# Attention of a fused eight-core block: another order of each engine's calls, an fp32 output product, and the first weights split during the mixture

**Profile.** How to read it: one execution, slowest core, us unless ns; L and a number is a source line. 1 busy time by engine, 2 the same in 40 slices (tenths; PEclk the granted TensorE clock), 3 DMA queues, 4 the chain that set the end, 5 groups by cost and what they waited for, 6 DMA issues and landing times. The chain is left out here.

```text
span 710.0 us, 10097 instructions; the slowest of 8 cores (705.3 to 710.0 us)
## 1 busy us (share of the span) xinstructions
PE 620.3 (87%) x3307; PEld 401.5 (57%) x3307; DVE 508.7 (72%) x838; ACT 439.5 (62%) x1059; POOL 398.2 (56%) x376
## 2 busy tenths in 40 slices
PE   5899999889888987789999969888988789899977
PEld 3577787323233332467788646656666456666655
DVE  2887877589967998488798676658665447565655
ACT  4477777575527552647777656854585646754765
POOL 1579998267705773258999744555453044514532
PEclk9899999888999799999999999989999999999999
DMA  6920000200000000300000050000000000000000
GB/s 158 334 69 0 1 2 0 81 0 1 1 0 0 0 1 0 120 1 0 2 1 0 1 211 28 1 2 0 1 2 2 19 1 1 3 1 0 2 2 16
DMA packets 4308, 18.92 MB, mean 27 GB/s; under 512 B 1312, under 2 KB 1952, under 8 KB 2848
## 3 DMA queue, kind: packets, MB, share of 16 engines
q1 hardware_dynamic: 4256, 18.27, 7.9%
HBM read 18.01 MB, written 0.26 MB: 26 GB/s over the span
## 5 line engine op out<-in xcount | busy, mean ns | idle before, releaser
L583 POOL TENSOR_TENSOR hlm<-hm,hhm 128x512 fp32r<-128x512 f32 x90 | 123.4, 1371 | 2.7 <-ACT hhm L540 2.6
L533 ACT ACTIVATE sgm<-banks 128x512 f32<-128x512 f32 x92 | 54.9, 597 | 51.4 <-PE banks L458 51.2
L917 POOL TENSOR_TENSOR dBu_mamba<-dtu_mamba,Bs_mamba 128x1024 f32<-128x1024 f32 x30 | 70.4, 2350 | 25.0 <-ACT Bs_mamba L817 22.0
L454 PE MATMUL banks<-xhm,wghm 128*128 128x512 f32 x184 | 75.8, 412 | 9.1 <-DVEq L308 6.8
L312 DVE TENSOR_TENSOR gum<-banks,sgm 128x512 f32<-128x512 f32 x88 | 60.6, 688 | 25.4 <-ACT sgm L533 25.0
L458 PE MATMUL banks<-xlm,wghm 128*128 128x512 f32 x184 | 74.6, 405 | 0.0
L455 PE MATMUL banks<-xhm,wglm 128*128 128x512 f32 x184 | 74.1, 403 | 0.0
L932 DVE TENSOR_TENSOR_SCAN hs_mamba<-banks,dBu_mamba 128x1024 f32<-128x1024 f32 x32 | 72.9, 2282 | 0.6 <-ACT banks L836 0.4
L777 PE MATMUL banks<-ffn_raw,ident 128*128 128x512 f32 x128 | 70.1, 677 | 0.0
L320 DVE TENSOR_TENSOR hm<-banks,gum 128x512 f32<-128x512 f32 x88 | 59.7, 682 | 8.2 <-POOL hlm L583 5.5
L540 ACT ACTIVATE hhm<-hm 128x512 fp32r<-128x512 f32 x92 | 57.5, 625 | 9.7 <-DVE hm L320 7.0
(11 more groups left out here) (266 smaller groups left out, 1532.3 us busy)
## 6 DMA issues: line engine op xcount, KB each, us to landing
expert_raw<-in_experts SPq DMA_DIRECT2D x7, 1152.0 KB, 15.8
ffn_raw<-in_ffn SPq DMA_DIRECT2D x2, 2069.0 KB, 8.3
rot<-in_consts SPq DMA_DIRECT2D x2, 1024.0 KB, 6.8
mamba_w<-in_mamba SPq DMA_DIRECT2D x2, 696.0 KB, 6.5
expert_raw<-in_experts SPq DMA_DIRECT2D x2, 192.0 KB, 4.5
expert_raw<-in_experts SPq DMA_DIRECT2D x1, 384.0 KB, 5.9
cell_w<-in_cell SPq DMA_DIRECT2D x1, 321.5 KB, 2.8
X<-in_x SPq DMA_DIRECT2D x1, 256.0 KB, 2.6
```

The costliest lines, as they stand in the source:

```text
L454: pe.matmul(ps[:, bank, :], lhsT=wgh[:, s, at:at + P], rhs=xh[:, :], start=True, stop=False)
L533: act.activation(sg[:, q % 2, :], ps[:, 2 + q % 2, :], ACT.Silu).then_inc(silu.sem, 1)
L583: pool.tensor_tensor(hl[:, j % RING, :], h[:, j % HRING, :], hh[:, j % RING, :].bitcast(F32), ALU.subtract).then_inc(low.sem, 1)
L917: pool.tensor_tensor(dBu[:, slot, :, :], dtu[:, :, :], Bs[:, slot, :].unsqueeze(1).to_broadcast([P, HALF, T]), ALU.mult).then_inc(driven.s ...
```

**Starting point.**

| | before |
|---|---|
| measured times | 710.62, 715.34, 748.22 us (median 715.34) |
| the profiled execution | 711.8 us, span 710.0 us on its slowest core |
| spans of the eight cores | 705.3 to 710.0 us |
| busy of the span | PE 620.3 us, DVE 508.7 us, ACT 439.5 us, POOL 398.2 us |
| second mixture ends, attention of f3 begins | about 406.6 and 414.5 us |
| attention of the first layer of f3 | 414.5 to 468.6 us |
| attention of the last layer of f5 | about 639.7 to 693.7 us |

**Task.**

```python
x = x + 0.5 * moe(norm(x))                  # 64 experts, 8 of them weighted per token
x = x + mamba2layers(norm(x))
x = x + 0.5 * moe(norm(x))                  # "m2"
x = x + 0.5 * local_attention_2layers(norm(x))   # "f3"
x = x + gated_recurrence(norm(x))
x = x + 0.5 * local_attention_2layers(norm(x))   # "f5"

# one attention layer (8 heads of 64, windows of 64 keys and the window before)
h = shift_token(x); q, k, v = split(h @ wqkv)
q, k = rotary(l2norm(q) * qs), rotary(l2norm(k) * ksc)
o = softmax(mask(q @ k.T * 8)) @ v          # per window of 64
x = x + o @ wo
h = layernorm(shift_token(x)) @ w1 + b1; a, g = split(h)
x = x + (a * gelu(g)) @ w2 + b2
```

**Modification.** In the layer normalisation ahead of f3, ACT and DVE no longer carry all of the split: the high parts of the first weights are made by ACT during the second mixture, behind the calls of four of its steps, and the third low piece is POOL's. The output weights wo are no longer among the split ones; they are used as they are in one fp32 product for each pair. The heads' output is copied once, by DVE, where ACT made a high and DVE a low part. Value copies are dealt two to ACT and six to DVE (four and four before), and each half of the turned probabilities has an engine of its own choosing. A turn is one half at a time, a rotation and a maximum are each cut in two calls, and the lists of all engines are in another order. The rows that only rename or re-wire semaphores are left out.

```diff
+FIRST_SPLIT = [26, 30, 34, 38]
+VALUES_BY = {"act": [2, 5], "dve": [1, 0, 3, 4, 6, 7]}
+TURNED_BY = {"act": [(0, 0), (1, 1), (3, 0), (3, 1)], "dve": [(0, 1), (1, 0), (2, 0), (2, 1)]}
+HEADS_BY = {"act": [], "dve": [0, 1, 2, 3]}
-FFN_PACK = offsets([("wq", 512), ("wqr", 512), ("wk", 512), ("wkr", 512), ("wv", 512), ("wo", 512), ("w1", 2 * HID),
-                    ("w2", 3 * P), ("b1", 6), ("ln_g", 1), ("ln_b", 1), ("b2", 1),
+FFN_PACK = offsets([("wq", 512), ("wqr", 512), ("wk", 512), ("wkr", 512), ("wv", 512), ("w1", 2 * HID),
+                    ("w2", 3 * P), ("wo", 512), ("b1", 6), ("ln_g", 1), ("ln_b", 1), ("b2", 1),
...
# layer_norm_phase, scalar
-            if first is not None:
-                first.high(act, (0, 1))
...
-            if first is not None:
-                first.high(act, (2, 3))
+        if first is not None:
+            @block.gpsimd
+            def _(pool):
+                first.low(pool, (2,))
# layer_norm_phase, vector, at its end
-            if first is not None:
-                first.low(dve, (2,))
# moe_phase, scalar, at the end of a step
+                    if first is not None and q in FIRST_SPLIT:
+                        first.high(act, (FIRST_SPLIT.index(q),))
# attention_phase, tensor
-                    pe.wait_ge(oh.sem, oh.at(p + 1))
-                    pe.matmul(ps[:, SUM, :], lhsT=h[:, c], rhs=oTh[:, p, :], start=(p == 0), stop=False)
-                    pe.matmul(ps[:, SUM, :], lhsT=l[:, c], rhs=oTh[:, p, :], start=False, stop=False)
-                    pe.wait_ge(ol.sem, ol.at(p + 1))
-                    last = pe.matmul(ps[:, SUM, :], lhsT=h[:, c], rhs=oTl[:, p, :], start=False, stop=(p == LAST))
+                    heads_copied(pe, p)
+                    last = pe.matmul(ps[:, SUM, :], lhsT=wo[:, c], rhs=oT[:, p, :], start=(p == 0),
+                                     stop=(p == LAST))
# attention_phase, tensor: the order from the seventh value product on
                 values(6)
+                project(3, 1)
+                q_norm(2)
                 values(7)
-                project(2, 0)
-                q_norm(2)
-                scores(1)
-                turn(0)
-                project(3, 1)
-                weigh(0)
                 k_norm(3)
                 project(3, 0)
+                turn(0, 0)
                 scores(2)
-                turn(1)
+                turn(0, 1)
                 q_norm(3)
+                turn(1, 0)
+                weigh(0)
+                scores(3)
+                turn(1, 1)
+                turn(2, 0)
                 weigh(1)
-                scores(3)
                 out_product(0)
-                turn(2)
+                turn(2, 1)
+                turn(3, 0)
+                weigh(2)
+                turn(3, 1)
                 out_product(1)
-                weigh(2)
-                turn(3)
                 weigh(3)
                 out_product(2)
                 out_product(3)
# attention_phase, vector
-                def low_o(p):
-
-                    dve.wait_ge(oh.sem, oh.at(p + 1))
-                    dve.tensor_tensor(oTl[:, p, :], ps[:, OUT, :], oTh[:, p, :].bitcast(F32),
-                                      ALU.subtract).then_inc(ol.sem, 1)
+                def copy_o(p):
+
+                    dve.wait_ge(pv.sem, pv.at(p + 1))
+                    dve.tensor_copy(oT[:, p, :], ps[:, OUT, :]).then_inc(ocb.sem, 1)
...
```

More of the change, by code:

```diff
@@ L225, in moe_schedule, with moe_phase @@
     return steps + [(None, [k]) for k in range(j, CHUNKS)]
-def moe_phase(pr, tag, load=None):
+def moe_phase(pr, tag, load=None, first=None):
     nc, ps, X, XN = pr.nc, pr.psum, pr.X, pr.XN
@@ L1147, in both @@
     def both(name):
-        return pr.ffn_high[:, layer, o[name][0]:o[name][1]], pr.ffn_low[:, layer, o[name][0]:o[name][1]]
+        return pr.ffn_high[layer][:, o[name][0]:o[name][1]], pr.ffn_low[layer][:, o[name][0]:o[name][1]]
     def part(name):
@@ L1183, in high @@
             c = FFN_PIECES[k]
-            act.activation(pr.ffn_high[:, 0, c], pr.ffn_raw[:, c], ACT.Copy).then_inc(self.w_high.sem, 1)
+            act.activation(pr.ffn_high[0][:, c], pr.ffn_raw[:, c], ACT.Copy).then_inc(self.w_high.sem, 1)
     def low(self, engine, pieces):
@@ L1190, in low @@
             engine.wait_ge(self.w_high.sem, self.w_high.at(k + 1))
-            engine.tensor_tensor(pr.ffn_low[:, 0, c], pr.ffn_raw[:, c], pr.ffn_high[:, 0, c].bitcast(F32),
+            engine.tensor_tensor(pr.ffn_low[0][:, c], pr.ffn_raw[:, c], pr.ffn_high[0][:, c].bitcast(F32),
                                  ALU.subtract).then_inc(self.w_low.sem, 1)
@@ L1210, in attention_phase @@
     both, part = ffn_weights(pr, layer)
-    rot = pr.rot[:, layer, :, :]
+    rot, wo = pr.rot[:, layer, :, :], part("wo")
     ctx = ExitStack()
@@ L1249, in attention_phase @@
         vp = pr.step("f_v_proj", NW)
-        va = pr.step("f_v_even", NW // 2)
-        vb = pr.step("f_v_odd", NW // 2)
+        va = pr.step("f_v_by_act", len(VALUES_BY["act"]))
+        vb = pr.step("f_v_by_dve", len(VALUES_BY["dve"]))
         sim = pr.step("f_sim", PAIRS)
@@ L1258, in attention_phase @@
         turned = pr.step("f_turned", HEADS)
-        pta = pr.step("f_turned_copied_a", PAIRS)
-        ptb = pr.step("f_turned_copied_b", PAIRS)
+        pta = pr.step("f_turned_by_act", len(TURNED_BY["act"]))
+        ptb = pr.step("f_turned_by_dve", len(TURNED_BY["dve"]))
         pv = pr.step("f_pv", PAIRS)
-        oh = pr.step("f_o_high", PAIRS)
-        ol = pr.step("f_o_low", PAIRS)
+        oca = pr.step("f_o_by_act", len(HEADS_BY["act"]))
+        ocb = pr.step("f_o_by_dve", len(HEADS_BY["dve"]))
         wod = pr.step("out_projected", 1)
@@ L1274, in unit, with wait_copied, values_copied, turned_copied @@
             return 2 * p + (0 if isk else 1)
+        def wait_copied(engine, by, name, a, b):
+            order, step = (by["act"], a) if name in by["act"] else (by["dve"], b)
+            engine.wait_ge(step.sem, step.at(order.index(name) + 1))
+        def values_copied(engine, w):
+            wait_copied(engine, VALUES_BY, w, va, vb)
+        def turned_copied(engine, p, a):
+            wait_copied(engine, TURNED_BY, (p, a), pta, ptb)
+        def heads_copied(engine, p):
+            wait_copied(engine, HEADS_BY, p, oca, ocb)
         def three_passes(pe, out, w, x, start, stop):
@@ L1332, in values @@
                     if before:
-                        copied = va if before[-1] % 2 == 0 else vb
-                        pe.wait_ge(copied.sem, copied.at(before[-1] // 2 + 1))
+                        values_copied(pe, before[-1])
                     c = slice(w * WIN, (w + 2) * WIN)
@@ L1361, in scores, with turn, weigh @@
                     last.then_inc(sim.sem, 1)
-                def turn(p):
-                    for a in range(2):
[L1367 to L1382, removed]
+                def turn(p, a):
+                    pe.wait_ge(pn.sem, pn.at(2 * p + a + 1))
+                    if p:
+                        turned_copied(pe, p - 1, a)
+                    else:
+                        for w in range(NW):
+                            values_copied(pe, w)
+                    for at in range(4 * a, 4 * a + 4):
+                        last = pe.transpose(ps[:, TURN + a, (at % 4) * P:(at % 4 + 1) * P], Pr[:, p % 2, at, :],
+                                            pr.ident[:, :])
+                    last.then_inc(turned.sem, 1)
+                def weigh(p):
+                    for a in range(2):
+                        turned_copied(pe, p, a)
                     if p:
-                        pe.wait_ge(ol.sem, ol.at(p))
+                        heads_copied(pe, p - 1)
                     for w in range(NW):
@@ L1412, in _ @@
                 values(0)
-                project(0, 0)
                 k_norm(0)
                 values(1)
+                project(0, 0)
+                values(2)
+                q_norm(0)
                 project(1, 1)
-                q_norm(0)
-                values(2)
-                project(1, 0)
                 scores(0)
                 values(3)
+                project(1, 0)
                 k_norm(1)
@@ L1496, in probs, with copy_turned @@
                     last.then_inc(expd.sem, 1)
-                def copy_turned(p):
-                    act.wait_ge(turned.sem, turned.at(2 * p + 1))
+                def copy_turned(p, a):
+                    act.wait_ge(turned.sem, turned.at(2 * p + a + 1))
                     if p:
                         act.wait_ge(pv.sem, pv.at(p))
-                    act.activation(PT[:, 0:4, :].rearrange("p w q -> p (w q)"), ps[:, TURN, :],
+                    act.activation(PT[:, 4 * a:4 * a + 4, :].rearrange("p w q -> p (w q)"), ps[:, TURN + a, :],
                                    ACT.Copy).then_inc(pta.sem, 1)
-                def high_o(p):
+                def copy_o(p):
                     act.wait_ge(pv.sem, pv.at(p + 1))
```

(110 more changed lines are left out.)

68 lines of the change are left out of this document (34 added, 34 removed).

**After the run.** The edit saved 3.5% of the run time.

| | before | after |
|---|---|---|
| median of the measured times | 715.37 us | 688.65 us (687.27 to 691.16) |
| profiled execution: time, span of the slowest core | 711.8, 710.0 us | 688.7, 686.9 us |
| ratio of after to before | | 0.9652, interval 0.9594 to 0.9709 |
| busy PE / DVE / ACT / POOL | 620.3 / 508.7 / 439.5 / 398.2 us | 617.0 / 513.6 / 425.8 / 400.4 us |

What follows compares the result with a forecast made beforehand. No engine was taken as the limit alone; the chain between fixed lists of calls sets a layer's end. 3.5 - 0.5 + 2.5 - 2.7 + 8.5 = 11 us off the profiled 711.8 us gave about 701 us, range 690 to 712 us.

Steps and rivals of the forecast that it cites:

- Removing the split from the normalisation: Normalisation ahead of f3: ACT's high parts leave for the mixture, 3.5 us saved, 0.5 us taken back in the mixture.
- The shorter end of each layer: End of the four attention layers: one copy replaces a high copy and a low part, saving about 0.6 us each, 2.5 us.
- The fp32 product against it: Output product in the attention layers: sixteen plain fp32 products in place of three fp32r passes add about 2.7 us of TensorE.
- The order and the freed ACT: Four attention layers: halved turns, later first weighing and freed ACT recover about half of TensorE's 17.4 us waits, 8.5 us.
- The feared way to the other side: Attention layers: new order meets real durations badly, DVE becomes the late engine, each layer loses 2.5 us; ends near 719 us.

**Why the prediction was right in its direction and wrong in its size.**

The forecast was 701 us, 690 to 712, with "within 2%" the likeliest outcome; the kernel took 688.65 us, a ratio of 0.9652 (0.9594 to 0.9709), just below the low end and faster by more than 2%.

**The main cause.** ACT computes the exponentials of the third and fourth pair of heads in one row, and an attention layer ends a nearly fixed time after the last of them. The change made that last exponential come sooner. Counted from the layer's first cast of its input, and on average over four layers on each of eight traced cores, it ended at 46.4 us before and at 41.4 us after; the layer, up to its residual add, took 52.8 us and takes 47.3 us. These four layers make 22.0 us of the 24.4 us between the average spans. The tail from that exponential to the add hardly changed: where TensorE's clock stayed at its upper level it was 6.0 us before and is 5.9 us after. It stayed near 6.0 us in five of the six kernels with the fp32 product that were traced; in the two with three passes and the new order it was 6.8 us, and 6.7 us in the one that turns whole pairs behind a row with a single gap. Two runs moved parts of this row with little else. In a kernel with half of the new order the third pair's exponentials were moved up by 3.5 us, to the 33.0 us at which they begin in the changed kernel: the layer still took 50.6 us, as the row's last one ended at 44.6 us. When the fourth pair's were moved up too, the last one ended at 41.7 us and the layer took 48.4 us.

**Removing the split from the normalisation: right.** 3.5 us saved and 0.5 us lost in the mixture were expected; the stretch from the mixture's last add to the attention's first cast fell from 8.74 to 6.19 us, 2.55 us, and by as much on all eight cores. No run made this change alone. In the mixture nothing was lost: it ends at 403.5 us before and at 403.2 us after, on average over the cores. ACT's timeline shows one 0.95 us copy; the silu behind it starts 2.37 us after the one before, the next one 1.83 us after it, so two steps still take 4.20 us:

```profile
378.11 0.60 ACT L537 ACTIVATE sgm<-banks 128x512 f32<-128x512 f32 x1 [0.48 <-PE banks L462]
...
379.63 0.95 ACT L1190 ACTIVATE ffn_high<-ffn_raw 128x906 fp32r<-128x906 f32 x1
380.48 0.58 ACT L537 ACTIVATE sgm<-banks 128x512 f32<-128x512 f32 x1
...
382.31 0.60 ACT L537 ACTIVATE sgm<-banks 128x512 f32<-128x512 f32 x1 [0.22 <-PE banks L462]
```

**The shorter end of each layer: wrong, the first step that failed.** 0.6 us a layer, 2.5 us in all, was expected from one copy of the heads in place of a high copy and a low part. The copy did save 0.63 us, but the last fp32 product took the same 0.63 us back: of three passes only the last had waited for the low part, and the residual add started 0.59 us behind it; the whole fp32 product waits for the copy, and the add starts 1.22 us behind it. At the upper clock level the tail was 6.0 us before, 6.0 us with the product alone, and 5.9 us with the whole change. On the slowest cores the four tails together did shrink by 2.4 us, about the sum that was expected. That agreement is luck: it comes from stretches in the kernel before in which TensorE was granted 1.2 GHz, and they reached into 17 of 32 tails, which took 6.5 to 7.2 us.

**The fp32 product against it: the wrong price.** The prediction charged 2.7 us because one fp32 product costs TensorE more than three fp32r passes. That cost is real: two instructions 0.43 to 0.44 us apart, 0.87 us, where three passes of 0.23 us took 0.70 us. But TensorE sat idle for 6.26 us of a 53.3 us layer, so its work is not the limit and the charge did not apply as such. What the product does cost is the 0.63 us at each layer's end, which the prediction did not have. The two steps together were forecast at a loss of 0.2 us and came out near nothing. With this product alone, in the old order, the kernel nevertheless took 705.12 us beside 712.28 us (ratio 0.9889), 7 to 8 us less: ACT's high copies had stood ahead of its exponentials and between them, and without them the last one ended 1.2 us sooner in the first layer of f5. The prediction had named these freed copies, but inside its step on the order.

**The order and the freed ACT: right mechanism, size too small.** 8.5 us was forecast, half of 17.4 us of three TensorE waits. The last exponential came 5.1 us sooner on average, 20 us over the four layers: 4.3 us of it with the product alone, and 16 us with the order behind it. The step that failed is taking TensorE's largest waits, and half of them, as the measure. They summed to 4.4 us a layer, half of them to 2.1, and the last exponential alone gave back 5.1; the time of a layer follows the end of ACT's row of exponentials, which the waits of TensorE only reflect. With half of the new order alone the gain was nearly all lost: in the first layer of f5 it took 50.1 us with the first half, 50.3 with the last, 50.8 with neither, 47.1 with both.

**The feared way to the other side did not come.** DVE took on 2.0 us of work a layer and was still not late as a whole. It did become the engine that holds a row when one call stands wrong: in the new order with three passes, one ACT call behind the third pair's exponentials and not amid them cost 705.78 us against 698.54 us, by way of DVE's next copy and bias.

**What to carry to other kernels.**

In a pipeline of fixed lists, look for the row of work whose last item the stage's end follows at a constant distance (at one clock level), and measure every reordering by when that last item ends; neither the start of the row nor the busiest engine's waits told the size here. Move producers of that row (scores, maxima, biases) ahead of the copies and products that consume it, on every engine at once, since half the move gained 0.5 to 0.7 us where the whole gained 3.7. Work on an engine that is idle 6 us in 53 may be made dearer if that takes calls off the engine in the row; but count what it adds behind the last hand-over, here 0.63 us, for there it is paid in full.

**What the runs showed of the hardware.**

A tiny DVE instruction can last as long as the GpSimd instruction beside it. In the changed kernel the bias, 128x4 elements of two SBUF inputs, takes 0.16 us as a rule, but here it started within 0.01 us of GpSimd's product, lasted 1.30 us, and ACT's first exponential waited 1.73 us for it:

```profile
592.55 1.30 DVE L1692 SCALAR_TENSOR_TENSOR nbf<-mxf,cqf 128x4 f32<-128x4 f32 x1
592.56 1.26 POOL L1586 TENSOR_TENSOR kff<-kff,knf 128x512 f32<-128x512 f32 x1
```

This also explains why the same layer comes in two lengths some 1.1 us apart in several kernels: core 2 of the changed kernel had one layer of 45.9 us, whose row began at 31.7 us and in which this bias took 0.16 us, beside three of 47.1 to 47.2 us, in which it took 1.30 us. The same pairing makes two small copies of 64x256 dear in the first feed-forward part, where GpSimd makes low weight parts (slowest core, changed kernel); elsewhere the pair takes 0.49 or 0.95 us:

```profile
462.27 4.33 POOL L1206 TENSOR_TENSOR ffn_low<-ffn_raw,ffn_high 128x906 fp32r<-128x906 f32 x2 [1.17 <-SPq L1839]
...
462.38 4.36 DVE L1941 COPY h2f<-XN 64x256 f32<-64x256 f32 x2
```

The Trainium skill, page "SBUF — State Buffer", section "SBUF: two separate sides", says that VectorE (in a two-port mode, or with two SBUF inputs) and GpSimd share a pair of ports under an exclusive lock, and that whoever comes second waits for the whole instruction. The durations agree in both cases: 1.30 us beside 1.26, and 4.36 us beside 4.33; in the first, the two starts are too close to tell who came second. As an estimate from 4.36 us here and 0.49 to 0.95 us elsewhere, some 3.5 us of the first feed-forward part are still to be had, if the low parts go elsewhere; this was not tried.

What a stretch at TensorE's lower level costs depends on where in the layer it lies. In the kernel before it cost 0.5 to 1.2 us where it reached into the tail of a layer, and 1.0 us in the two layers of f5 in which it began at 38 us. In the changed kernel it began 34 to 35 us into five of 32 layers, where the fourth pair's scores are due, and those took 48.5 to 49.5 us where layers without it took 45.9 to 47.5 us.
